# Attention values of both halves issued alternately into two PSUM banks, and output weights centered by ScalarE

### What does this kernel compute?

```python
def _dequant(codes, scales):                 # codes 0..15, one scale per 128 rows
    return (codes.astype(jnp.float32) - 8.0) * jnp.repeat(scales, GS, axis=0)
q = hidden_states @ _dequant(q_codes, q_scales)   # 32 query heads, 8 key/value heads, HD = 128
k = hidden_states @ _dequant(k_codes, k_scales)
v = hidden_states @ _dequant(v_codes, v_scales)
...
q = _rope(q)
k = _rope(k)
...
scores = jnp.einsum('bhqd,bhkd->bhqk', q, k) * scale + mask[None, None]
attn = jax.nn.softmax(scores, axis=-1)
out = jnp.einsum('bhqk,bhkd->bhqd', attn, v)
out = out.transpose(0, 2, 1, 3).reshape(b, s, NH * HD)
return out @ _dequant(o_codes, o_scales)
...
x = _layernorm(x + _L0_attn_ref(x, ...))
x = _layernorm(x + _L0_xattn_ref(ctx_4096, x, ctx_4096))
x = _layernorm(x + _L0_ffn_ref(x, ...))
```

### What does the change do?

Three things change. The values of both halves are issued in one step, tile by tile, half 0 into `ps_o` and half 1 into `ps_p`, so that neighbouring matmuls read different 64-row halves; `ps_p` also takes the turned probabilities, so `turn_p` now waits until the previous group's values have been split. The centering of the output weights (`center_out`) goes from VectorE to ScalarE. All slots are laid out anew; GpSimd has the same steps as before, in the same order up to the last group, where `normalise` now follows `context_low`.

```diff
 AT = {
-    "project": (0.00, 2.52, 3.48, 6.20, 18.92, 22.94, 25.51, 32.27, 34.93, 35.69, 36.34, 38.53),
+    "project": (0.00, 6.64, 19.13, 19.41, 20.31, 30.03, 32.82, 39.34, 44.66, 48.73, 49.53, 58.10),
...
-    "center_out": (70.58,),
-    "scale_low": (90.19,),
-    "scale_high": (94.79,),
+    "center_out": (93.41,),
+    "scale_low": (135.22,),
+    "scale_high": (147.69,),
...
-    "values": (113.94, 117.76),
-    "split_high": (101.42, 109.30),
-    "split_low": (105.03, 121.17),
-    "output": (119.23, 129.37, 132.05, 155.77),
-    "load": (7.56,),
+    "values": (166.12,),
+    "split_high": (165.40, 177.41),
+    "split_low": (161.92, 168.37),
+    "output": (190.39, 192.08, 214.28, 233.68),
+    "load": (50.09,),
 }
-BEGIN = (0.00, 39.19, 78.81, 118.34, 157.86, 197.46, 237.21, 276.90)
+BEGIN = (0.00, 67.78, 135.50, 203.17, 270.81, 338.39, 406.01, 473.52)
...
-        def o_bank(g, j):
-
-            return ring[0] if g == NKV - 1 and j == 1 else ps_o
+        o_bank = [ps_o, ps_p]
...
+                elif what == "center_out":
+                    act.wait_ge(wo_in[g], 16)
+                    nc.scalar.activation(wo[:, g, :], wo[:, g, :], ACT.Copy, bias=-8.0).then_inc(wo_centered, 1)
...
-                elif what == "center_out":
-                    dve.wait_ge(wo_in[g], 16)
-                    nc.vector.tensor_scalar(wo[:, g, :], wo[:, g, :], -8.0, None, ALU.add).then_inc(wo_centered, 1)
...
                 elif what == "turn_p":
                     pe.wait_ge(pn_ready, g + 1)
                     if g >= 1:
                         pe.wait_ge(pt_ready, g)
+                        pe.wait_ge(ol_ready, 2 * g)
...
                 elif what == "values":
+
                     pe.wait_ge(pt_ready, g + 1)
                     pe.wait_ge(v_ready, g + 1)
-                    if o_bank(g, i) is ring[0]:
-                        free_bank(2 * BLOCKS * NKV)
-                    elif 2 * g + i >= 1:
-                        pe.wait_ge(ol_ready, 2 * g + i)
+                    if g >= 1:
+                        pe.wait_ge(ol_ready, 2 * g - 1)
                     for t in range(TILES):
-                        ins = nc.tensor.matmul(o_bank(g, i)[:, t * TOK:(t + 1) * TOK], vt[rows_of(i), par, t, :],
-                                               pt[rows_of(i), par, t, :], start=True, stop=True)
-                    ins.then_inc(values, 1)
+                        for half in range(2):
+                            ins = nc.tensor.matmul(o_bank[half][:, t * TOK:(t + 1) * TOK], vt[rows_of(half), par, t, :],
+                                                   pt[rows_of(half), par, t, :], start=True, stop=True)
+                            if t == TILES - 1:
+                                ins.then_inc(values, 1)
```

More of the change, by code:

```diff
@@ L71 @@
 AT = {
-    "project": (0.00, 2.52, 3.48, 6.20, 18.92, 22.94, 25.51, 32.27, 34.93, 35.69, 36.34, 38.53),
[L73 to L76, removed]
-    "center_out": (70.58,),
-    "scale_low": (90.19,),
-    "scale_high": (94.79,),
-    "cross_k": (33.98,),
-    "cos_k": (32.26,),
-    "swap_k": (35.09,),
@@ L101 @@
-    "load": (7.56,),
-}
-BEGIN = (0.00, 39.19, 78.81, 118.34, 157.86, 197.46, 237.21, 276.90)
-ONCE = {"mask": -1.73, "context": 342.24, "context_turned": 249.60, "context_low": 367.85, "context_turned_low": 291.79}
+    "project": (0.00, 6.64, 19.13, 19.41, 20.31, 30.03, 32.82, 39.34, 44.66, 48.73, 49.53, 58.10),
+    "scale": (-6.21, 10.05, 21.60, 26.74, 41.24, 47.98),
+    "sum": (-16.88, -13.38, -4.49, -0.94, 0.12, 8.13, 2.71, 16.51, 23.17,
+            22.31, 23.57, 25.53, 28.02, 34.84, 40.03, 35.33, 50.21, 50.87),
@@ new lines @@
+    "center": (-26.70, -10.35, 11.72),
+    "center_out": (93.41,),
+    "scale_low": (135.22,),
+    "scale_high": (147.69,),
+    "cross_k": (44.46,),
+    "cos_k": (63.68,),
+    "swap_k": (65.86,),
+    "finish_k": (76.05,),
+    "cross_q": (-15.04, -8.61),
+    "cos_q": (23.78, 43.76),
+    "swap_q": (36.12, 84.19),
+    "finish_q": (-10.05, 35.35),
+    "scores": (111.99,),
+    "top": (95.35,),
+    "exp": (116.37, 117.81),
+    "inverse": (116.43,),
+    "normalise": (75.63,),
+    "turn_v": (154.54,),
@@ L107, in order @@
+    "copy_v": (158.09,),
+    "turn_p": (159.91,),
+    "copy_p": (158.74,),
+    "values": (166.12,),
[3 more added lines that the diff above has]
+    "load": (50.09,),
+}
+BEGIN = (0.00, 67.78, 135.50, 203.17, 270.81, 338.39, 406.01, 473.52)
+ONCE = {"mask": 44.81, "context": 470.87, "context_turned": 436.28, "context_low": 547.72, "context_turned_low": 547.37}
 def order(*names):
@@ L415, in _ @@
             act.wait_ge(scale_in, 16)
-            for what, g, i in order("scale", "mask", "exp", "swap_q", "swap_k", "copy_v", "copy_p", "split_high", "context",
+            for what, g, i in order("scale", "center_out", "mask", "exp", "swap_q", "swap_k", "copy_v", "copy_p", "split_high", "context",
                                     "context_turned"):
@@ L477, in _ @@
                         act.wait_ge(out_done, REP * (g - 1))
-                    nc.scalar.activation(split_view(oh[:, par, i]), turned_view(o_bank(g, i)), ACT.Copy).then_inc(oh_ready, 1)
+                    nc.scalar.activation(split_view(oh[:, par, i]), turned_view(o_bank[i]), ACT.Copy).then_inc(oh_ready, 1)
             def x1_high(j):
@@ L557, in _ @@
             dve.wait_ge(scale_in, 16)
-            for what, g, i in order("center", "sum", "center_out", "scale_low", "scale_high", "cross_k", "cos_k", "cos_q",
+            for what, g, i in order("center", "sum", "scale_low", "scale_high", "cross_k", "cos_k", "cos_q",
                                     "finish_k", "top", "inverse", "split_low"):
@@ L640, in _ @@
                     dve.wait_ge(oh_ready, 2 * g + i + 1)
-                    nc.vector.tensor_tensor(split_view(ol[:, par, i]), turned_view(o_bank(g, i)), split_view(oh[:, par, i]),
+                    nc.vector.tensor_tensor(split_view(ol[:, par, i]), turned_view(o_bank[i]), split_view(oh[:, par, i]),
                                             ALU.subtract).then_inc(ol_ready, 1)
```

### What does the profiler show before the change?

One profiled execution on the slowest core, in us unless ns is written; L12 is line 12 of the kernel. 1 busy time (PEld: TensorE's weight loads), 2 busy tenths in 40 slices (PEclk: granted clock), 3 DMA queues, 4 the chain that ended last, 5 costly groups with the idle time before them and its releaser, 6 DMA issues.

```text
span 228.4 us, 4497 instructions; the slowest of 8 cores (222.1 to 228.4 us)
## 1 busy us (share of the span) xinstructions
PE 199.6 (87%) x1496; PEld 133.7 (59%) x1496; DVE 174.5 (76%) x371; ACT 129.2 (57%) x372; POOL 88.1 (39%) x97
## 2 busy tenths in 40 slices
PE   7456878989999999999999954999999978999980
PEld 2333566757668668677676622543466667687740
DVE  1489889999999999999999616527888786423384
ACT  3454558585694764976956516221799877432330
POOL 8324646557436464574274721400443320000002
PEclk9799597999999999999999996799999999999995
DMA  6999999999999999999999997000000000000002
GB/s 153 152 173 172 167 165 213 146 196 209 209 199 171 206 211 182 229 171 161 213 198 183 194 175 123 16 3 0 0 4 0 4 0 3 3 0 0 3 0 92
DMA packets 8085, 26.83 MB, mean 117 GB/s; under 512 B 1184, under 2 KB 1632, under 8 KB 8064
## 3 DMA queue, kind: packets, MB, share of 16 engines
q0 software_dynamic: 3744, 14.81, 39.4%
q1 hardware_dynamic: 3696, 11.35, 21.7%
q10 hardware_dynamic: 624, 0.39, 0.7%
HBM read 40.77 MB, written 0.59 MB: 181 GB/s over the span
## 4 chain that ended last, share of the span: by engine, by line
PE 57%; DMA 17%; DVE 16%; issue 6%; ACT 2%; POOLq 0%; POOL 0%; DVEq 0%; ACTq 0%
DMA s_rows<-s_parts 14%; PE ring L797 7%; PE ring L798 6%; PE acc L809 4%; PE acc L811 4%; PE acc L810 4%; PE ps_o L852 4%; PE ring L878 4%; DVE part L589 4%; PE ps_s L824 3%; DMA w<-in_w_qkv 3%; PE acc L929 2%; PE acc L930 2%; PE acc L901 2%; PE ring L920 2%
## 5 line engine op out<-in xcount | busy, mean ns | idle before, releaser
L797 PE MATMUL ring<-xh,w 128*128 128x256 f16 x192 | 49.4, 291 | 12.0 <-DVE w L550 6.7
L798 PE MATMUL ring<-xl,w 128*128 128x256 f16 x192 | 49.3, 290 | 0.0
L589 DVE SCALAR_TENSOR_TENSOR part<-ring,sc_qkv,part 128x256 f32<-128x256 f32 x96 | 45.1, 482 | 4.8 <-ACT part L425 4.4
L425 ACT ACTIVATE part<-ring,sc_qkv 128x256 f32<-128x256 f32 x48 | 22.7, 475 | 32.6 <-PE ring L798 23.5
L797 PEld LDWEIGHTS ring<-xh,w 128*128 128x128 f16 x192 | 20.2, 105 | 24.6 <-issue 10.6
L371 POOL TENSOR_TENSOR q_rot<-q_rot,q_sw 128x512 f32<-128x512 f32 x16 | 21.1, 1320 | 34.7 <-DVE q_rot L290 34.7
L290 POOL TENSOR_TENSOR q_js<-q_all,table 128x512 f32<-128x512 f32 x16 | 25.0, 1565 | 5.6 <-DVE q_all L589 5.5
L809 PE MATMUL acc<-wo,oh 128*128 128x512 f16 x64 | 24.8, 388 | 0.0
L810 PE MATMUL acc<-wo_low,oh 128*128 128x512 f16 x64 | 24.8, 388 | 0.0
L811 PE MATMUL acc<-wo,ol 128*128 128x512 f16 x64 | 24.8, 387 | 0.0
L397 POOL TENSOR_TENSOR rstd<-meanvar,minus_half 128x1 f32<-128x1 f32 x6 | 3.5, 582 | 50.8 <-DVE meanvar L656 50.8
(11 more groups left out here) (127 smaller groups left out, 467.1 us busy)
## 6 DMA issues: line engine op xcount, KB each, us to landing
s_rows<-s_parts SPq DMA_DIRECT2D x8, 1024.0 KB, 20.5
w<-in_w_qkv POOLq DMA_DIRECT2D x6, 768.0 KB, 15.0
wo<-in_w_out POOLq DMA_DIRECT2D x8, 512.0 KB, 20.7
w<-in_w_ffn POOLq DMA_DIRECT2D x5, 768.0 KB, 17.8
w<-in_w_qkv POOLq DMA_DIRECT2D x6, 256.0 KB, 10.8
x<-in_x_t SPq DMA_DIRECT2D x2, 256.0 KB, 4.0
r<-in_x_nat SPq DMA_DIRECT2D x1, 512.0 KB, 23.3
x<-in_ctx_nat SPq DMA_DIRECT2D x1, 512.0 KB, 18.6
```

The lines of the kernel that those rows point to most:

```text
L425: nc.scalar.activation(part[:, n % 3, 0, :], ring[2 * n % RING][:, 0:TOK], ACT.Copy, scale=sc_qkv[:, g, i, 0:1]).then_inc(act_scaled, 1)
L589: nc.vector.scalar_tensor_tensor(out, ring[(2 * n + c // 2) % RING][:, c % 2 * TOK:(c % 2 + 1) * TOK], sc_qkv[:, g, block_i, c:c + 1], par ...
L797: nc.tensor.matmul(out, lhs, xh[:, c, :], start=True, stop=False)
L798: m = nc.tensor.matmul(out, lhs, xl[:, c, :], start=False, stop=True)
```

### How long did it take before?

| | |
|---|---|
| median of 3 runs | 228.84 us (228.55 to 232.5) |
| the profiled execution | 230.25 us, span 228.4 us on its slowest core, core 1 |
| spans of the 8 cores | 222.1 to 228.4 us |
| PE (TensorE matmul) busy | 199.6 us, 87% |
| DVE (VectorE) busy | 174.5 us, 76% |
| ACT (ScalarE) busy | 129.2 us, 57% |
| POOL (GpSimd) busy | 88.1 us, 39% |
| DMA | 26.83 MB; HBM read 40.77 MB |

### What was predicted before the run?

The prediction took the late groups to be bound by the broadcast scales' transfer. It counted 1.5 us ahead of that wait, 1 us from the last group's values and 1 us from layout: 3.5 off 228.8, about 225.3 us, range 220.0 to 229.8.

### Faster or slower?

Change in run time: +3.0%.

The changed kernel takes 236.12 us (median of 4 runs, 235.46 to 236.53), the kernel before 229.53 us in the same session. The ratio is 1.030, 95% interval 1.024 to 1.036: slower by 3%, where 225.3 us was forecast. The spans of its cores are 229.5 to 234.6 us; the trace is that of core 6. In some executions of any of these kernels the cores of a die show a lower granted clock and the time is some per cent longer; the ratios leave these out, among them three of the five of the kernel with the old slots (246.45 to 247.03 us).

A forecast was written before the change was run, and what follows sets the result against it.

The forecast's parts named there:

- the transfer of the broadcast scales: Late group: scales issued at 105.01 us, 31.13 us in landing, then VectorE's scaling at 136.22 us; this chain sets the end.
- some 8 us saved per engine: Savings over the eight groups ahead of the wait for the late scales; only 1.5 us was counted towards the end.
- the scales land within 2 us of where they did: Late scales: same bytes over always busy DMA engines, same issue order, so landing moves by less than 2 us.
- the last group's values: Behind the wait for the late scales: the last group's values lose 1 us.
- the layout: Behind the wait: fewer value and output matmuls left for after it, saving about 1 us more.
- alternated values: Matmuls on different 64-row halves overlap, each writing its own bank: about 1.06 us of TensorE a group, 8.5 us over eight.
- The centering: Takes 0.69 us of VectorE per group; estimated 2 us on ScalarE, which is 78% busy and can just take it.
- The named danger: ScalarE's centering queues ahead of the scaling freeing projection banks; TensorE starves 0.5 us or more a group, about 232 us.
- The slower side: Slower by over 2%, chance 0.10; strongest way was ScalarE's 2 us centering pass, giving about 232 us.

The follow-up runs named there:

- the kernel with the old slots: The changed kernel's two new steps (alternated values, centering on ScalarE) with the slots of the kernel before; 233.22 and 235.02 us, ratio 1.022.
- another layout: The changed kernel with only VectorE's second scaling (scale_high) moved, from ahead of a sum to behind cos_q; 232.30 us, ratio 1.013.

### Why was the prediction wrong?

The main cause of the 3% is that the new slots put VectorE's scaling of the output weights under GpSimd's operations, and VectorE waits there until GpSimd is done. Before the change a scaling met a GpSimd operation in most groups as well, but there GpSimd waited (2.12 us instead of 1.28 us) and VectorE lost nothing. In the middle groups the multiplication takes 2.77 us instead of 1.22 us, and a group 16.02 us (before: 15.1 to 15.4); in the last stretch one takes 6.18 us, under the two subtractions of the context. These multiplications, one a group, take 14.1 us more in all. With that multiplication alone moved a few instructions later (it then starts 6.2 us behind the first scaling of its group instead of 3.0 us) the kernel took 232.30 us, with the two subtractions alone moved behind all scalings 232.14 us, and with both 230.91 us, against 236.12 us as changed: the ratio to the kernel before falls from 1.030 to 1.008, which is three quarters of the loss.

The Trainium skill, "SBUF — State Buffer", section "Who interferes with whom", states that a VectorE instruction with two SBUF inputs contends with a GpSimd instruction that reads SBUF, and that the one that comes second is blocked until the first has finished. As to the block the traces agree: the long scalings end 1.09 us after GpSimd's op ends, and where the meeting fell the other way GpSimd's op took 2.12 us or 2.18 us instead of 1.28 us. As to who comes second the starts of the records do not bear the rule out: VectorE's record starts at 93.09 us, GpSimd's at 93.49 us, and VectorE was held.

Point by point:

- The prediction had the late groups bound by the transfer of the broadcast scales, so that of some 8 us saved per engine ahead of it 1.5 us count, and the scales land within 2 us of where they did. The step that failed is what it took for granted there: every instruction at its old duration, and nothing for VectorE and GpSimd operations that meet, so that the engines could only be faster. They were slower. By the sixth of the eight groups the first scaling began at 123.97 us, 7.8 us later than before (116.19 us). The wait for the transfer took most of that back: it was 6.6 us long before and is gone after. So the seventh group's first scaling began at 138.09 us, only 1.9 us later than before (136.22 us). Then came the 5 us under GpSimd's subtractions, with no slack behind them. The wait as it stood before:

```profile
136.22 1.23 DVE L600 TENSOR_TENSOR wo_low<-wo,s_rows 128x2048 f16<-128x2048 f16 x1 [6.57 <-DMA s_rows<-s_parts]
```

- That this transfer absorbs what the engines save ahead of it was right as a mechanism. With the two subtractions out of the way, moving the multiplication made the seventh group's first scaling 6.0 us earlier (133.35 instead of 139.37 us) but the last group's only 0.5 us (147.24 instead of 147.77 us), behind a wait of 5.50 us for its scales, and the kernel 1.2 us faster. The last scales landed at 147.15 us there; before the change the last group's scaling, which waited for them too, began at 145.20 us.
- Behind the wait the last group's values were to lose 1 us and the layout another. From the last group's first scaling to the end of the attention part it took 11.9 us before and 12.6 us after the change. With both moves it took 10.3 us, 1.6 us less than before, so the 2 us were about right once the meetings at the end are out of the way.
- That alternated values save 1.06 us of TensorE a group was right: both halves now take 1.07 us, where each took 1.06 us. The Trainium skill, "TensorEngine Tiling (Array Packing)", section "Gotcha 1: PSUM Pressure", says that different row tiles write to different PSUM banks; the two halves do so here, and the trace agrees. But alone, in the old slots, the alternation left a group at 15.13 us: VectorE sets the pace there. The time ratio was 0.996 (0.991 to 1.000), no clear gain.
- The centering was to move 0.69 us off VectorE and to cost ScalarE an estimated 2 us. The sizes were right (0.6 us a group in VectorE's pace, 1.91 us). The named danger, that the pass sits ahead of the scaling that frees the projection banks, is real in the old slots: with it there VectorE idles 1.70 us and a group takes 16.32 us, 1.2 us more than with the alternation alone. In the new slots it does save its 0.6 us a group (15.47 us against 16.07 us), but no gain in time came of it: with both moves the ratio is 1.008 with the centering on ScalarE and 1.004 with it on VectorE, intervals overlapping.
- The slower side was given as about 232 us, through ScalarE's pass. The measured time was 4 us beyond that, by another way which the list of rivals lacked: a new order decides not only which semaphore is waited for, but which VectorE and GpSimd operations meet. The row for it stood in the trace of the kernel before: the same GpSimd op at 2.12 us in one place and 1.27 us in another.

Left open: what makes up the last 0.8% with both moved. Meetings remain: three of VectorE's centerings of the projection weights are held there, 2.20 to 2.38 us instead of 0.42 us. The groups are 15.47 us long instead of 15.1 to 15.4, and VectorE waits 0.92 us in each for a part that ScalarE scales late. Neither was isolated. What decides which engine loses a meeting is not settled either.

### What carries over to other kernels?

When an order of work is laid out anew, look at every VectorE instruction with two SBUF operands and ask what GpSimd is doing at that moment; a slot some 3 us away was worth 3.8 us of a 236 us kernel here. Ask it of the others too: one-input centerings were held here as well. Look for it in the groups by a mean duration that moved while the shape did not, and for "issue" time in the chain. A wait that ends on a transfer can hide such losses ahead of it and swallow gains ahead of it alike, so read off first how much slack it holds (6.6 us here) and what stands behind it, where every microsecond counts.

### What did the runs show of the hardware that was not expected?

- The order in which the records start does not say who waits. VectorE's scaling at 93.09 us, with GpSimd's op recorded from 93.49 us on and GpSimd's issue of a transfer directly before it, was held until 95.86 us. In another layout it started at 93.48 us, GpSimd's op at 93.64 us, and it was GpSimd that took 2.18 us. The issue directly before does not decide it alone: in the kernel before such an issue ran from 85.03 to 85.72 us, VectorE's scaling started at 85.49 us and GpSimd's op at 85.73 us, and there it was GpSimd that took 2.12 us.
- VectorE's one-input centering of `w` (128x1024 float16) is held too where it meets GpSimd: one of them began at 44.29 us and took 2.38 us instead of 0.41 us, to the end of a GpSimd op at 46.37 us and 0.3 us more.
- Held VectorE time counts as busy in the profile: VectorE stood at 10.00 of 10 us with 18 instructions where it had stood there with 25.
